# Routing steps placed ahead of the shared tiles, and a layer norm in two parts, in a two-layer gated cross-attention kernel

### What is the reference?

```python
# first feed-forward: router of 8 experts, top 1, and one shared expert
logits = x @ router_w
expert_idx = jnp.argmax(logits, axis=-1)
score = jax.nn.sigmoid(jnp.max(logits, axis=-1))
xs = x * score[:, None]
for e in range(n_experts):
    m = (expert_idx == e)[:, None]
    xe = jnp.where(m, xs, 0.0)
    h = jax.nn.silu(xe @ gate_w[e]) * (xe @ up_w[e])
    out = out + jnp.where(m, h @ down_w[e], 0.0)
shared = jax.nn.silu(x @ shared_gate_w) * (x @ shared_up_w) @ shared_down_w
...
x = x + jnp.tanh(g_ffn[0]) * _L0_ffn_ref(_layernorm(x, axis=-1), ...)
x = x + jnp.tanh(g_xattn[1]) * _L1_xattn_ref(_layernorm(x, axis=-1), ...)
```

### What does the change do?

The first part moves routing forward. TensorE turns the last input pair within the gate product of tile 2, and computes its logits right after the down product of tile 1; the positions follow the down product of tile 2. VectorE takes the logits before the hidden product of tile 3, and computes the slots before that of tile 4. ScalarE computes the score's exponential and the scaling one step sooner. The banks change with it (`logits3` 7 to 4, `pos` 6 to 0). The second part splits the layer norm ahead of the second attention: variances and power of tiles 0 to 3 after the second pair's residual, tiles 0 and 1 normalised and copied for TensorE after the third pair's, the rest after the fourth.

```diff
@@ banks
-            + [("gu_1", 5), ("hT_0", 2), ("y_0", 3)] + [("gu_2", 1), ("hT_1", 6), ("y_1", 7)] + [("xnT3", 0)]
-            + [("gu_3", 5), ("hT_2", 2), ("logits3", 7), ("y_2", 3)] + [("gu_4", 1), ("hT_3", 6), ("y_3", 7)]
-            + [("gu_5", 5), ("hT_4", 2), ("y_4", 3), ("pos", 6)] + [("gu_6", 1), ("hT_5", 6), ("y_5", 7)]
+            + [("gu_1", 5), ("hT_0", 2), ("y_0", 3)] + [("gu_2", 1), ("hT_1", 6), ("xnT3", 0), ("y_1", 7)]
+            + [("logits3", 4)] + [("gu_3", 5), ("hT_2", 2), ("y_2", 3)] + [("pos", 0)] + [("gu_4", 1), ("hT_3", 6), ("y_3", 7)]
+            + [("gu_5", 5), ("hT_4", 2), ("y_4", 3)] + [("gu_6", 1), ("hT_5", 6), ("y_5", 7)]
@@ GpSimd
-            rstd_of(4)
+            rstd_of(4, 0, NT // 2)
+            rstd_of(5, NT // 2)
...
-            rstd_of(5, 0, FIRST)
-            rstd_of(6, FIRST)
+            rstd_of(6, 0, FIRST)
+            rstd_of(7, FIRST)
@@ ScalarE
             shared_hidden_T(0)
-            shared_silu(2)
             shared_hidden_T(1)
             input_T0(3)
+            shared_silu(2)
             shared_silu(3)
             shared_hidden_T(2)
+            act.wait_ge(max_ready, 1)
+            act.activation(score[:, :], best[:, 0, :], ACT.Exp, scale=-1.0).then_inc(score_exp_ready, 1)
             shared_silu(4)
             shared_hidden_T(3)
-            act.wait_ge(max_ready, 1)
-            act.activation(score[:, :], best[:, 0, :], ACT.Exp, scale=-1.0).then_inc(score_exp_ready, 1)
+            act.wait_ge(score_ready, 1)
+            scale_rows(range(0, 4))
             shared_silu(5)
             shared_hidden_T(4)
-            act.wait_ge(score_ready, 1)
-            scale_rows(range(0, 4))
+            scale_rows(range(4, NT))
             shared_silu(6)
             shared_hidden_T(5)
-            scale_rows(range(4, NT))
@@ TensorE
             shared_step(0)
-            shared_step(1)
-            turn_input(tail0, 0, 3)
-            shared_gate_up(3, lambda: shared_hidden_T(2))
+
+            def turns():
+                shared_hidden_T(1)
+                turn_input(tail0, 0, 3)
+
+            shared_gate_up(2, turns)
+            shared_down(1)
             tail0.claim(pe, "logits3")
             tail0.filled(logits0(3), "logits3")
-            shared_down(2)
+            shared_step(2)
+            positions(tail0, 0, NT, 1)
             shared_step(3)
             shared_step(4)
-            positions(tail0, 6, NT, 1)
             shared_step(5)
             shared_step(6)
@@ VectorE
             shared_result(0)
             shared_hidden(2)
             shared_result(1)
-            shared_hidden(3)
             tail0.wait_full(dve, "logits3")
...
             choose(lg, 0, chosen[:, NT:2 * NT, :])
             running_sums(NT, 1)
+            shared_hidden(3)
             shared_result(2)
+            slots(tail0, 0, NT, slot0[:, :], 0)
             shared_hidden(4)
             dve.wait_ge(score_exp_ready, 1)
             step.then(ts(score[:, :], score[:, :], 1.0, None, ALU.add))
             dve.reciprocal(score[:, :], score[:, :]).then_inc(score_ready, 1)
             shared_result(3)
             shared_hidden(5)
-            slots(tail0, 6, NT, slot0[:, :], 0)
+            tile_experts(tile_expert[:, 0:TILES0], ET0, EW0)
             shared_result(4)
             shared_hidden(6)
-            tile_experts(tile_expert[:, 0:TILES0], ET0, EW0)
...
                 step.then(stt(X[:, pair], ga[:, pair], gates[:, 1, 0:1], X[:, pair], ALU.mult, ALU.add))
                 row_stats((2 * p, 2 * p + 1))
-
-            def first_tokens():
-                step.settle()
-                tokens1(0)
-
-            layernorm(4, step, {1: first_tokens})
+                if p == QUADS // 2 - 1:
+                    variances(range(NT // 2))
+                if p == QUADS - 2:
+                    dve.wait_ge(rstd_ready, 4)
+                    normalise(0, step)
+                    normalise(1, step)
+                    step.settle()
+                    tokens1(0)
+
+            variances(range(NT // 2, NT))
+            for t in (2, 3):
+                normalise(t, step)
+            dve.wait_ge(rstd_ready, 5)
+            for t in range(NT // 2, NT):
+                normalise(t, step)
             step.settle()
```

More of the change, by code:

```diff
@@ L1401, in logits0 @@
                 tail0.wait_emptied(pe, f"xnT{p}")
-                return logits_of(psum[7][:, bass.ds((p % 3) * 2 * E, 2 * E)], router, inputT0, p)
+                bank = tail0.bank("logits012" if p < 3 else "logits3")
+                return logits_of(psum[bank][:, bass.ds((p % 3) * 2 * E, 2 * E)], router, inputT0, p)
             probs_T(tail0, 0, QUADS - 1, 0)
@@ L1965, in _ @@
             shared_result(1)
-            shared_hidden(3)
             tail0.wait_full(dve, "logits3")
-            tail0.empty(ts(logits[:, 6 * E:NT * E], psum[7][:, 0:2 * E], 1.0, None, ALU.mult), "logits3")
+            tail0.empty(ts(logits[:, 6 * E:NT * E], psum[4][:, 0:2 * E], 1.0, None, ALU.mult), "logits3")
             for name in ("logits012", "logits3"):
@@ L2069, in _, with tokens1 @@
             hidden_T0(ffn0_tail, "hT1", 0, 6, 1)
+            def tokens1(pair):
+                ts(xn[:, :, :].rearrange("p a d -> p (a d)"), XN[:, bass.ts(pair, 2 * D)], 1.0, None, ALU.mult).then_inc(xn1_ready, 1)
             ga = GA.rearrange("p t d -> p (t d)")
@@ L2079, in _ @@
                 row_stats((2 * p, 2 * p + 1))
-            def tokens1(pair):
-                ts(xn[:, :, :].rearrange("p a d -> p (a d)"), XN[:, bass.ts(pair, 2 * D)], 1.0, None, ALU.mult).then_inc(xn1_ready, 1)
-            def first_tokens():
-                step.settle()
-                tokens1(0)
-            layernorm(4, step, {1: first_tokens})
+                if p == QUADS // 2 - 1:
[12 more added lines that the diff above has]
+                normalise(t, step)
             step.settle()
@@ L2133, in attend1 @@
                 if not front:
-                    dve.wait_ge(rstd_ready, 5)
+                    dve.wait_ge(rstd_ready, 6)
                     for p in range(QUADS - 1):
@@ L2158, in _ @@
             dense_lo(1)
-            dve.wait_ge(rstd_ready, 6)
+            dve.wait_ge(rstd_ready, 7)
             normalise_pair(QUADS - 1)
```

### What does the profiler show before the change?

How to read it: one execution, slowest core, us unless ns; L and a number is a source line. 1 busy time by engine, 2 the same in 40 slices (tenths; PEclk the granted TensorE clock), 3 DMA queues, 4 the chain that set the end, 5 groups by cost and what they waited for, 6 DMA issues and landing times.

```text
span 551.6 us, 8880 instructions
## 1 busy us (share of the span) xinstructions
PE 445.1 (81%) x2623; PEld 346.7 (63%) x2624; DVE 311.2 (56%) x707; ACT 252.7 (46%) x556; POOL 198.2 (36%) x194
## 2 busy tenths in 40 slices
PE   3589889888479992168885999759999999999980
PEld 2447657654235551156663878649888889889970
DVE  5876795864212221645665278245777666766650
ACT  2538766535213333022551266545665555566640
POOL 4100000235500003541000100175888888888741
PEclk9969997999879997588998699968999999999995
DMA  6990000069212212399601234544555555565514
GB/s 208 368 382 27 20 19 2 26 243 256 77 57 82 81 59 86 80 215 211 143 0 58 95 135 190 200 172 153 169 164 163 159 150 152 164 173 162 162 20 95
DMA packets 35866, 74.17 MB, mean 134 GB/s; under 512 B 4280, under 2 KB 27840, under 8 KB 35776
## 3 DMA queue, kind: packets, MB, share of 16 engines
q0 software_dynamic: 11568, 44.31, 29.2%
q1 hardware_dynamic: 24272, 29.53, 15.8%
HBM read 56.13 MB, written 18.74 MB: 136 GB/s over the span
## 4 chain that ended last, share of the span: by engine, by line
PE 65%; DVE 14%; issue 8%; ACT 8%; POOL 2%; DMA 1%; POOLq 0%; DVEq 0%; ACTq 0%
PE bank L1212 17%; PE bank L1665 13%; PE bank L1205 10%; PE bank L1459 6%; ACT att L878 4%; PE bank L1656 4%; PE bank L1657 3%; PE bank L1378 2%; PE bank L1611 2%; PE bank L1613 2%; PE bank L1612 2%; PE bank L1280 2%; DVE wB_parts L2106 2%; DVE att L1871 1%; DVE smax L1870 1%
## 5 line engine op out<-in xcount | busy, mean ns | idle before, releaser
L706 POOL TENSOR_TENSOR rstd<-var_eps,minus_half 128x8 f32<-128x8 f32 (+2 forms) x6 | 7.4, 1240 | 162.9 <-DVE var_eps L1810 162.9
L1205 PE MATMUL bank<-ident,rings 128*128 128x128 f32 x150 | 29.1, 303 | 35.3 <-issue 27.5
L796 POOL TENSOR_TENSOR early<-early 128x512 f32<-128x512 f32 (+1 forms) x46 | 52.1, 1156 | 7.6 <-ACT early L1121 7.2
L1665 PE MATMUL bank<-base_down_hi,hidT_hi 128*128 128x320 f32 x161 | 53.5, 332 | 1.2 <-DVE hidT_lo L2271 1.2
L2235 DVE TENSOR_TENSOR early<-bank,proj 128x512 f32<-128x512 f32 (+1 forms) x92 | 52.9, 615 | 2.6 <-PE bank L1657 1.9
L1665 PE MATMUL bank<-base_down_hi,hidT_lo 128*128 128x320 f32 x161 | 49.7, 309 | 0.0
L1665 PE MATMUL bank<-base_down_lo,hidT_hi 128*128 128x320 f32 x161 | 49.7, 309 | 0.0
L1205 PEld LDWEIGHTS bank<-ident,early 128*128 128x128 f32 x241 | 29.0, 146 | 30.3 <-issue 20.1
L1205 PE MATMUL bank<-ident,early 128*128 128x128 f32 x241 | 37.6, 286 | 10.7 <-POOL tile_expert L666 9.1
L788 POOL DMA_INDIRECT sum_rows<-yrow,add_ids x23 | 37.0, 1610 | 24.6 <-DVE yrow L2259 21.2
L1205 PEld LDWEIGHTS bank<-ident,rings 128*128 128x128 f32 x150 | 19.3, 155 | 40.4 <-issue 33.9
(11 more groups left out here) (285 smaller groups left out, 1092.1 us busy)
## 6 DMA issues: line engine op xcount, KB each, us to landing
base_rows<-proj SPq DMA_DIRECT2D x8, 896.0 KB, 3.5
region<-in_L_ffn_gate_B POOLq DMA_DIRECT2D x2, 1792.0 KB, 16.5
region<-in_L_ffn_up_B POOLq DMA_DIRECT2D x2, 1792.0 KB, 33.7
expert_inputs<-yrow SPq DMA_DIRECT2D x2, 1024.0 KB, 9.0
region<-in_L_ffn_gate_w SPq DMA_DIRECT2D x2, 1024.0 KB, 9.0
region<-in_L_ffn_up_w SPq DMA_DIRECT2D x2, 1024.0 KB, 9.9
region<-in_L_ffn_down_w SPq DMA_DIRECT2D x2, 1024.0 KB, 10.9
rings<-expert_inputs SPq DMA_DIRECT2D x16, 128.0 KB, 2.0
```

What stands on the lines that cost most here:

```text
L796: pool.tensor_tensor(hid[:, t % 2, lo:hi], act_g[:, t % 2, lo:hi], hid[:, t % 2, lo:hi], ALU.mult).then_inc(hid1_ready, 1)
L1205: ins = pe.transpose(out[0:blk.shape[1], at:at + rows], blk, idt[0:rows, 0:rows])
L1665: ins = pe.matmul(psum[6][:, at:at + R + D], h[:, f, :], w[:, f, at:at + R + D], start=(f == 0 and w is down_hi and h is hidT_hi), stop=(f ...
```

### What were the times without the change?

| what | before |
|---|---|
| median of 3 runs | 552.6 us (551.8 to 554.15) |
| profiled execution, its own time | 553.84 us |
| profiled execution, span | 551.6 us |
| granted clock of TensorE, mean | 0.913 |
| busy: TensorE / VectorE / ScalarE / GpSimd | 81% / 56% / 46% / 36% |
| chain that ended last | TensorE 65%, VectorE 14%, issue 8%, ScalarE 8% |

### Faster or slower?

New time over old: 0.9734, so faster.

The changed kernel takes 537.48 us (median of 4 runs, 536.03 to 539.53) against 552.2 us for the kernel before in the same comparison: ratio 0.9734, 95% interval 0.9686 to 0.9783, which is 14.7 us less (12.0 to 17.3). The forecast was 542.8 us, with a range down to 540.3. Ratios in this document are taken over all executions of the two kernels and can differ a little from the quotient of two medians.

What follows compares the result with a forecast made beforehand. The prediction held that around the change TensorE twice waits for routing data, not its own work. Savings of 4.3 (first scatter), 0.8 (clock) and 4.7 us (layer norm) summed to 9.8, giving 542.8 us, range 540.3 to 546.5.

Steps and rivals of the forecast that it cites:

- Slot numbers no longer arrive last, the scaling does: Before the first scatter: turn, logits and positions come some two shared steps earlier, leaving the scaling of rows last.
- The first scatter comes 4.3 us sooner: Ahead of the expert tiles: first scatter at 134.9 instead of 139.22, first rows turned at 148.5 instead of 152.85.
- the logits now add about 2 us to TensorE's stream: Shared tiles: the moved logits lengthen TensorE's stream ahead of ScalarE's scaling by about 2 us.
- The shared tiles end just ahead of the first expert rows: Before the expert tiles: shared tiles end near 147.5, just ahead of the first rows turned at 148.5.
- Half of 1.6 us back from the clock, 0.8: First four gate products: with about 1 us of idle the clock may stay up, saving up to 1.6 us; half counted.
- The power on half the columns and an unchanged way behind it, 4.7: Before the second attention: power about 1.1 us, TensorE starting 1.42 us later, at 227.1 instead of 231.88; 4.7 us less.
- Nothing later is late: After both waits: nothing later waits for a load that would now be late, so the parts' gains add.
- The sum, 9.8 us: Whole kernel: the gains of scatter, clock and layer norm, 4.3 + 0.8 + 4.7 us, give 542.8 us.

Runs made afterwards that it cites:

- the routing part alone: The kernel before with all of the routing part, layer norm ahead of the second attention left whole; 545.02 us, ratio 0.9884 to the kernel before.
- the layer norm part alone: The kernel before with layer norm in two parts and GpSimd's power in two halves, routing unmoved; 544.42 us, ratio 0.9877 to the kernel before.
- the first pair held back: The changed kernel, but its first two tiles normalised and copied for TensorE only after the second half's power; 543.42 us, ratio 0.9853 to the kernel before.

### Why the prediction had the two waits right and the gain too small

The main cause is two waits of TensorE that became shorter. Ahead of the first expert tile it idled 6.40 us and now 1.25; from VectorE's scaling of the last projection (the common point ahead of the change) to the first expert rows the kernel needs 32.11 us instead of 37.71. Ahead of the second attention it idled 20.55 us and now 15.38. That is 5.6 + 5.2 = 10.8 us. Against the kernel before, at some 551 us, the routing part alone gained 6.4 us (4.0 to 8.8), the layer norm part alone 6.8 us (4.6 to 9.0), and both together 12.9 and 14.7 us in two comparisons. Neither part touched the other's wait: the routing part alone left the second at 20.68 us, the layer norm part alone left the first at 6.43.

Step by step:

- *Slot numbers no longer arrive last, the scaling does: right.* The first scatter waits for ScalarE's scaling in the trace after. With the exponential and the scaling put back by one shared tile, scatter and expert rows came 3.2 and 3.1 us later.
- *The first scatter comes 4.3 us sooner: too little, it was 5.7.* Counted from the scaled projection it came after 24.08 us before (139.22 less 115.14) and 18.36 after. The step that failed is "the logits now add about 2 us to TensorE's stream" ahead of the scaling. ScalarE's activation of shared tile 4, behind which the scaling now stands, started 15.28 us after the scaled projection in the kernel before and 15.75 us after it in the changed one, so 0.5 us later and not 2:

```profile
130.42 0.38 ACT L938 ACTIVATE early<-bank 128x256 f32<-128x256 f32 x1 [3.16 <-PE bank L1378]
...
128.43 0.38 ACT L939 ACTIVATE early<-bank 128x256 f32<-128x256 f32 x1 [0.48 <-PE bank L1379]
```

  The turn and the logits of the last pair stood in TensorE's stream ahead of that tile before as well. They only changed place, and the turn now fills time in the gate product of tile 2 in which ScalarE copies the hidden rows, so that the down product of tile 1 no longer waits for it (0.75 us before). Positions no longer share a bank with the turned hidden rows, either: before, one of those turns waited 0.59 us for VectorE's slot arithmetic, which reads that bank:

```profile
137.66 0.41 PE L1205 MATMUL bank<-ident,early 128*128 128x128 f32 x2 [0.59 <-DVE route_tmp L2018]
```

- *The shared tiles end just ahead of the first expert rows: right in order, with more room.* From the scaled projection to the last shared product's end it was 31.3 us before and 30.9 after; the prediction had made it about 1 us longer.
- *Half of 1.6 us back from the clock, 0.8: missed.* With 1.25 us of idle in place of 6.40 the first four gate products took 3.69 and 3.63 us in the two traces of the changed kernel, against 3.58 before. With the first pair held back they took 3.77 us after 0.96 us of idle; only with the routing part alone, after 1.12 us, were they quicker, 2.98. In the changed kernel the clock was granted in full up to 146.6 us, through the first turn, and fell as the gate products began: it is 0.54, most of it 1.2 GHz, from 146.63 to 150.30, where TensorE is busy throughout. The Trainium skill, in "TensorE: Matmul & The Clock Gate", Part 1, "What's actually happening", says that the gate sets the clock "based on how busy the PE has been recently". By that rule a fall can come after the idle time behind it; the order in the trace fits this, and no run here shows which idle time it was.
- *The power on half the columns and an unchanged way behind it, 4.7: slightly small, it was 5.2.* The power took 1.06 us as estimated (1.1). It began 0.02 us after the last gather's record ends, where 0.30 us had been allowed, and normalising and copying took 1.34 us instead of 1.42.
- *Nothing later is late: right.* The second attention took 76.58 us instead of 77.82, and TensorE idled 16.8 us in it both times (length of the stretch, then busy time of PE, PEld, DVE, ACT and POOL, then granted clock, DMA share and GB/s; before, then after):

```profile
231.88:309.70 77.82, 61.01 (x381) 47.26 (x382) 45.73 (x87) 26.29 (x48) 11.94 (x8) 0.87 0.55 119
...
218.53:295.11 76.58, 59.77 (x381) 45.73 (x382) 47.84 (x95) 26.29 (x48) 13.90 (x9) 0.87 0.55 121
```

- *The sum, 9.8 us, was taken for the time, with 2.5 us of room below: this is what put the result outside the range.* The two waits alone give 10.8 us, since the misses in the way to the first rows (1.3 too little), in the layer norm (0.5 too little) and in the clock (0.8 too much) partly cancel, which is luck; 552.2 less 10.8 is 541.4 us, which is inside the range. The measured gain is 2.1 and 3.9 us more than the waits in the two comparisons. The prediction gave the rest of the kernel no term, and one kernel's executions spread by up to 6 us (548.65 to 554.82 for the kernel before).

What makes up the excess is settled only in part. In the first pair of traces it lies in stretches of unchanged code: 2.5 us in the first attention, 1.2 in the second, 2.3 behind it, most of that in the first dense products (0.43 us each against 0.23). The 2.5 us are not the change's: a kernel with all of the change but the first pair held back, the same code up to there, ran that stretch at 1.2 GHz too. A second trace of the kernel before ran the dense products at 0.23 us, so the kernel alone does not fix them. But they were slow in three of the four traces with 19.5 us or more of idle ahead of the second attention, and in none of the four with 15.4 us. Holding the first pair back by 4.1 us cost 4.8 us, known to about 2.6, which fits the wait alone and leaves room for some 3 us more.

So it stays open whether the shorter waits also save time at 1.2 GHz later on. Taking the time at 1.2 GHz in an execution as twice its span times one less its mean granted clock, it averaged 94.2, 95.5 and 95.4 us in three sets of executions of the kernel before (11, 17 and 10), and 84 us in both sets of the changed one (4 and 6). In between lie the routing part alone (86), the layer norm part alone (89) and the first pair held back (92); with the scaling put back it is 81, although the first wait is 3.1 us longer there. Among the executions of the kernel before, a microsecond more at 1.2 GHz went with 0.2 to 0.3 us more time, so 10 us less would be worth 2 to 3 us. That fits the excess, but it is a correlation. No run held the clock and varied the waits, and part of those 10 us is idle time itself.

### What carries over to other kernels?

Where an engine waits for the end of a chain of small steps, set the chain's steps between the tiles of independent work as early as their inputs allow, on every engine that takes part; here, with ScalarE's exponential and scaling left where they were, 3.1 of the 5.6 us were lost, because the scaling became the last step. Work that only changes its place in a stream must not be counted as added: compare the stream's end, not the moved item. In this kernel, where TensorE is busy for 81% of the span, two traces differed by 6 us in code that was not changed, so count the stages from a common point, and leave that spread in the range of a forecast.

### What did the runs show of the hardware beyond that?

The same instructions of the same program ran at 1.2 GHz in one execution and at 2.4 GHz in another: the first dense products took 0.43 and 0.23 us. In the first attention the granted clock stood at 0.51 to 0.52 for 6.9 us in which TensorE was busy without a gap, in three traces of eight; in the other five the same code ran at 1.00 there.

A tiny operation can cost microseconds beside GpSimd. Timeline of the changed kernel:

```profile
228.44 7.89 POOL L765 TENSOR_TENSOR base_lo<-att,base_hi 128x1792 fp32r<-128x1792 f32 x2 [3.90 <-DVE rings L2079]
...
228.85 3.58 DVE L2129 TENSOR_SCALAR nmax<-nmax 128x2 f32<-128x2 f32 x1
```

VectorE's scaling of two columns began 0.41 us into the first of GpSimd's two long subtractions (7.89 us together) and ended at 232.43, about where the first of them ends, 3.58 us later. TensorE stood idle 3.84 us ahead of its turn of the probabilities, which waits for the exponentials that need those two columns. The Trainium skill, in "SBUF — State Buffer", in "SBUF: two separate sides", says that GpSimd and some VectorE operations share one port pair by an exclusive lock, so that "the other fully blocks". The trace agrees with that. It is the same before and after (3.58 us in both), so it is no part of the result.
